# A fused pre-norm decoder block: experts by 128-token tiles, with the first experts' weights and the router lead-in prepared inside the last mixing batches

### What does this kernel compute?

```python
x = x + attention(layernorm(x))                      # 16 heads of 32, relative positions
x = x + gelu_tanh(layernorm(x) @ ctx.T) @ ctx        # per batch; ctx is 722 x 512
# third block: 8 experts of width 256, top 2
y = layernorm(x)
logits = unit(y) @ unit(centroids).T + y @ w_route.T
gates = softmax(where(logits >= second_largest(logits), logits, -inf))
h = gelu(einsum('bsd,edh->bseh', y, w1) + b1)        # exact gelu
expert_out = einsum('bseh,ehd->bsed', h, w2) + b2    # all 8 experts are computed
x = x + einsum('bse,bsed->bsd', gates, expert_out)
```

### What was edited?

The expert block works by 128-token tiles, 25 in all, in 7 groups of 3, 4, 4, 4, 4, 4 and 2 tiles, without regard to the batches. `up` is as before with 384, 512 or 256 tokens as columns. `down` now takes the hidden activations of one tile as weights and the 512 output columns of `w2` as moving data, 6 matmuls for one expert and tile, into one of three output buffers (`p_o`); the result has tokens on partitions. VectorE multiplies it by the gate, which is now one scalar per partition, and adds it into `acc`, which is loaded with the residual; the last expert's addition writes the tile to be stored. ScalarE computes the GELU twice, once into the high part and once in full; VectorE subtracts for the low part. `gate_rows`, the four output banks, their copy, the transposes back and the final additions are gone. The weights have three raw buffers; 12 pieces (three experts) are loaded and split, and the router's weights, the first group's tokens, their normalization, transposes and routing are worked on, in the mixing steps from i = B - 4 to i = B. The mixing block's raw output weight now lies in a context buffer, so the second batch's context load waits for its split. The diff, cut:

```diff
--- before.py
+++ after.py
...
 FC = E * EF // P
+TB = 4
+TILES = (3, 4, 4, 4, 4, 4, 2)
 MAX_REL = 512
+RAW = 3
+PRE = 3
+NPC = 4 * E
+GHI, GLO, GHI2, KG = 0, 32, 64, 96
 SCALE = float(HD) ** -0.5
...
-        phase_mix(nc, sem, x, ctx_n, ctx_t, wo_t, bo, ident, gate, npow, eps, first, norm, experts_load, q_d, k_d, v_d,
+        w_raw = outer.enter_context(nc.sbuf_tensor("p4_w_raw", [P, 3, DC * EF // 2], F32))
+        norm = ExpertNorm(nc, sem, outer, x2_d, ident, npow, eps, arena[0:E, 2912:2912 + D])
+        weights = ExpertWeights(nc, sem, outer, w1, w2, w_raw)
+        router = ExpertRouter(nc, sem, outer, norm, cent, w_route, b1, b2, arena[0:4 * E, 2912:2912 + D],
+                              arena[0:KG, 2400:2400 + D])
+        phase_mix(nc, sem, x, ctx_n, ctx_t, wo_t, bo, ident, gate, npow, eps, first, norm, weights, router, q_d, k_d, v_d,
                   mem_d, rel_d, x2_d)
-        phase_experts(nc, sem, w1, b1, w2, b2, w_raw, ident, npow, norm, arena, x2_d, out)
+        phase_experts(nc, sem, w_raw, ident, norm, weights, router, arena, out)
 
...
+class ExpertWeights:
...
+    def room(self, ctx, start, stop):
+        n = stop - start
+
+        def sb(name, shape):
+            return ctx.enter_context(self.nc.sbuf_tensor(f"p4_{name}_{start}", shape, F32R))
+
+        self.parts.append((start, stop, (sb("w1_hi", [P, n, DC, EF]), sb("w1_lo", [P, n, DC, EF])),
+                           (sb("w2_hi", [P, n, FC // E, D]), sb("w2_lo", [P, n, FC // E, D]))))
...
+    def load(self, sp, n):
+        if n >= RAW:
+            m = n - RAW
+            sp.wait_ge(self.lo_ok[m % 2], m // 2 + 1)
+        sp.dma_start(self.raw(n), self.source(n)).then_inc(self.ld[n % RAW], DMA)
+
+    def hi(self, act, n):
+        act.wait_ge(self.ld[n % RAW], DMA * (n // RAW + 1))
+        self.nc.scalar.activation(self.split_to(n)[0], self.raw(n), ACT.Copy).then_inc(self.hi_ok, 1)
+
+    def low(self, eng, n):
+        hi, lo = self.split_to(n)
+        eng.wait_ge(self.hi_ok, n + 1)
+        eng.tensor_tensor(lo, self.raw(n), f32(hi), ALU.subtract).then_inc(self.lo_ok[n % 2], 1)
+
+
...
         cn = [sb(f"cn{n}", [P, CC, D]) for n in range(2)]
...
@@ -822,8 +1060,13 @@
         def there(b):
             return not isinstance(b, int) or 0 <= b < B
 
-        def final(i):
-            return isinstance(i, int) and i == B
+        def left(i, n):
+
+            return isinstance(i, int) and i == B - n
+
+        def early(i):
+
+            return range((i + 3 - B) * 3, (i + 4 - B) * 3) if isinstance(i, int) and i >= B - 3 else ()
 
         def steps(eng, step, split=None):
...
                 step(j * 2, 0)
                 step(j * 2 + 1, 1)
-            for i in range(B - 2, B + 1):
+            for i in range(B - 4, B + 1):
                 step(i, i % 2)
 
         def turn(b, par):
...
+                        sp.wait_ge(wolo_ok, 1)
                     sp.dma_start(ct[par][:], row(ctx_t, b).rearrange("(n p) c -> p n c", p=P)).then_inc(ld_ct[par], DMA)
...
@@ -897,12 +1142,15 @@
                     for move, b in ((load_qk, i + 3), (load_rel, i + 3), (lambda b: load_ct(b, 1 - par), i + 1),
                                     (store_x2, i - 1), (load_v, i + 2), (load_mem, i + 2),
                                     (lambda b: load_cn(b, 1 - par), i + 1), (load_x, i + 2)):
-                        if move is load_x and isinstance(i, int) and i == B - 2:
+                        if move is load_x and left(i, 4):
                             sp.wait_ge(st_x2, DMA * GB)
-                            norm.load(sp, 0)
-                            experts_load(sp)
+                            norm.load(sp, g0)
+                            router.load(sp)
                         if there(b) and not (isinstance(b, int) and b == 0 and move in (load_v, load_mem, load_x)):
                             move(b)
+                    if isinstance(i, int) and B - 4 <= i < B:
+                        for n in range(3 * (i + 4 - B), 3 * (i + 5 - B)):
+                            weights.load(sp, n)
 
                 for n in range(REL_PLACES):
                     sp.wait_ge(sem(f"p2_st{n}"), DMA * len(range(n, REL_STORES, REL_PLACES)))
...
                                                     ALU.mult).then_inc(prob_ok, 1)
-                    if final(i):
+                    if left(i, 4):
+                        router.zeros(pool)
+                    if left(i, 3):
                         norm.centroid_power(pool)
-                        norm.scale(pool, 0)
+                        norm.scale(pool, g0)
+                    if left(i, 2):
+                        norm.unit(pool, g0)
...
+                    for n in early(i):
+                        if n % 2:
+                            weights.low(nc.gpsimd, n)
 
                 pool.wait_ge(ld_bo, DMA)
...
             def _(act):
                 def step(i, par):
-                    if final(i):
+                    if left(i, 3):
                         norm.centroid_squares(act)
-                        for b in range(GB):
-                            norm.hi(act, 0, 0, b, p_n[b])
-                        for b in range(GB):
-                            norm.square(act, 0, b)
+                        router.bias_hi(act)
...
+                    if left(i, 1):
+                        router.weights_hi(act, p_o)
+                        for t in range(TILES[0]):
+                            norm.hi(act, g0, t, p_n[t])
                     b = i + 2
                     if there(b):
                         act.wait_ge(nmax_ok, b + 1)
...
+                    for n in early(i):
+                        weights.hi(act, n)
 
                 def split():
...
-                    if final(i):
+                    if left(i, 3):
                         for half in range(2):
-                            norm.moments(dve, 0, half)
-                            if half == 0:
-                                norm.centroid_max(dve)
-                        norm.normalize(dve, 0)
+                            norm.moments(dve, g0, half)
+                        norm.centroid_max(dve)
+                        router.bias_low(dve)
+                    if left(i, 2):
+                        norm.normalize(dve, g0)
+                        norm.norm_max(dve, g0)
                         norm.centroid_scale(dve)
+                    if left(i, 1):
+                        router.weights_low(dve, p_o)
+                        for t in range(2):
+                            norm.lo(dve, g0, t, p_n[t])
...
-                    if final(i):
-                        for b in range(GB):
-                            norm.lo(dve, 0, 0, b, p_n[b])
+                    if left(i, 1):
...
+                    for n in early(i):
+                        if n % 2 == 0:
+                            weights.low(nc.vector, n)
 
...
+                def before_down(i):
+                    if left(i, 1):
+                        pe.wait_ge(x1_ok, B)
+                        router.weights_t(pe, p_o)
+                        pe.wait_ge(ptev_ok, HG * B)
+                        for t in range(2):
+                            norm.transpose(pe, g0, t, p_n[t])
+                    if left(i, 0):
+                        pe.wait_ge(router.lgt_ok, 1)
+                        router.logits_t(pe, g0, p_pt[1])
+
+                def after_down(i):
+                    if left(i, 1):
+                        pe.wait_ge(norm.xtlo_ok, 1)
+                        norm.transpose(pe, g0, 2, p_n[2])
+
+                def after_up(i):
+                    if left(i, 1):
+                        pe.wait_ge(router.cwlo_ok, 1)
+                        router.route(pe, g0, p_o)
 
                 def step(i, par):
...
-        w2_hi, w2_lo = sb("w2_hi", [P, FC, D], F32R), sb("w2_lo", [P, FC, D], F32R)
-        b1_col = sb("b1_col", [P, FC])
...
+        acc = arena[:, 0:TB * D].rearrange("p (t d) -> p t d", t=TB)
+        h = arena[:, TB * D:TB * (D + P)]
+        weights.room(ctx, PRE, E)
...
+        h_hi, h_lo = sb("h_hi", [P, 3, TB * P], F32R), sb("h_lo", [P, 3, TB * P], F32R)
+        o_sb = w_raw
+        p_o = [ps(f"po{n}") for n in range(3)]
         p_h = [ps(f"ph{n}") for n in range(2)]
...
+                def ffn(g, nxt):
+                    if nxt and not g.first:
+                        norm.load(sp, nxt)
+                    if g.first:
+                        for n in range(FIRST + RAW, NPC):
+                            weights.load(sp, n)
+                    for t in range(g.nt):
+                        sp.wait_ge(acc_ok, base(g) + turn(g, E - 1, t) + 1)
+                        sp.dma_start(rows(out_f, g, t), o_sb[:, t % RAW, :]).then_inc(st_o[t % RAW], DMA)
+                        if nxt and t < nxt.nt:
+                            load_acc(nxt, t)
+                    if nxt:
+                        for t in range(g.nt, nxt.nt):
+                            load_acc(nxt, t)
...
```

(193 more changed lines are left out.)

733 lines of the change are left out of this document (334 added, 399 removed).

### What does the profiler show before the change?

How to read it: one execution, slowest core, us unless ns; L and a number is a source line. 1 busy time by engine, 2 the same in 40 slices (tenths; PEclk the granted TensorE clock), 3 DMA queues, 4 the chain that set the end, 5 groups by cost and what they waited for, 6 DMA issues and landing times. The chain is left out here.

```text
span 1677.9 us, 28756 instructions
## 1 busy us (share of the span) xinstructions
PE 1539.8 (92%) x9992; PEld 1255.3 (75%) x9992; DVE 843.9 (50%) x1630; ACT 712.0 (42%) x1995; POOL 223.6 (13%) x296
## 2 busy tenths in 40 slices
PE   5999999846999999999999987999999999999997
PEld 4889998834555555555555545999999999999997
DVE  6877886424544444544444424554444454444342
ACT  4333433316676766766666724432222222222211
POOL 1000000003222232222322212310000000000000
PEclk9999999556999999999999997999999999999998
DMA  5434443786888788888788862321010111111010
GB/s 164 149 126 148 148 134 118 272 327 202 246 251 248 241 255 253 261 249 245 239 258 256 262 204 69 111 72 55 20 41 25 35 30 30 31 30 40 1 40 30
DMA packets 179828, 248.23 MB, mean 148 GB/s; under 512 B 76386, under 2 KB 105186, under 8 KB 179758
## 3 DMA queue, kind: packets, MB, share of 16 engines
q1 hardware_dynamic: 179758, 247.24, 46.9%
HBM read 180.86 MB, written 59.80 MB: 143 GB/s over the span
## 5 line engine op out<-in xcount | busy, mean ns | idle before, releaser
L1405 ACT ACTIVATE arena<-p_ph,p_b_col 128x400 f32<-128x400 f32 x128 | 76.2, 595 | 388.3 <-PE p_ph L55 388.1
L1505 DVE TENSOR_TENSOR arena<-arena,p_pg 128x400 f32<-128x400 f32 x128 | 73.0, 570 | 318.0 <-ACT arena L1405 315.2
L977 ACT ACTIVATE p_sc<-p_sc,p_nmax 100x100 f32<-100x100 f32 x512 | 185.5, 363 | 47.8 <-DVE p_nmax L1025 47.8
L53 PE MATMUL p_pout<-p_hg_hi,p_w_lo 128*128 128x400 f32 x512 | 183.2, 358 | 0.8 <-DVE p_hg_lo L1511 0.7
L1187 PE MATMUL p_px<-p_cn,p_gt 128*100 128x512 f32 (+1 forms) x384 | 180.1, 620 | 0.5 <-ACT p_gt L997 0.5
L53 PE MATMUL p_ph<-p_xnt_hi,p_w_lo 128*128 128x400 f32 x512 | 178.8, 349 | 0.0
L54 PE MATMUL p_ph<-p_xnt_lo,p_w_hi 128*128 128x400 f32 x512 | 177.9, 347 | 0.0
L55 PE MATMUL p_ph<-p_xnt_hi,p_w_hi 128*128 128x400 f32 x512 | 177.8, 347 | 0.0
L55 PE MATMUL p_pout<-p_hg_hi,p_w_hi 128*128 128x400 f32 x512 | 176.2, 344 | 0.0
L54 PE MATMUL p_pout<-p_hg_lo,p_w_hi 128*128 128x400 f32 x512 | 176.2, 344 | 0.0
L1163 PE MATMUL p_pup<-p_ct,p_xnt 128*100 128x360 f32 (+1 forms) x512 | 164.7, 474 | 0.0
(11 more groups left out here) (208 smaller groups left out, 3002.4 us busy)
## 6 DMA issues: line engine op xcount, KB each, us to landing
p_ct<-in_ctx_t SPq DMA_DIRECT2D x32, 1444.0 KB, 7.6
p_cn<-in_ctx_n SPq DMA_DIRECT2D x32, 1280.0 KB
rel_scratch<-p_rs SPq DMA_DIRECT2D x10, 2000.0 KB, 11.2
p_rel<-rel_scratch SPq DMA_DIRECT2D x128, 156.2 KB
p_w_raw<-in_w SPq DMA_DIRECT2D x32, 256.0 KB, 2.8
p_xt<-in_x SPq DMA_DIRECT2D x8, 800.0 KB
q_scratch<-p_q SPq DMA_DIRECT2D x8, 800.0 KB, 3.7
p_q_all<-p_q SPq DMA_DIRECT2D x32, 200.0 KB, 3.8
```

What stands on the lines that cost most here:

```text
L53: nc.tensor.matmul(out, w[1], x[0], start=first, stop=False)
L977: last = nc.scalar.activation(sc[:, h, :], sc[:, h, :], ACT.Exp, bias=nmax[:, h:h + 1], scale=SCALE, accum_out=sums[:, h:h + 1])
L1405: nc.scalar.activation(h[:, f % 2, :], p_h[f % 2][:, 0:GT], ACT.Gelu, bias=b1_col[:, f:f + 1]).then_inc(gelu_ok, 1)
L1505: nc.vector.tensor_tensor(h[:, f % 2, :], h[:, f % 2, :], p_g[:, 0:GT], ALU.mult).then_inc(mul_ok, 1)
```

### How fast was the old version?

| | before |
|---|---|
| time, median of 3 runs | 1685.28 us (1683.7 to 1686.97) |
| profiled execution: time, span | 1679.68 us, 1677.9 us |
| TensorE matmul busy | 1539.8 us (92%) |
| TensorE weight load busy | 1255.3 us (75%) |
| VectorE busy | 843.9 us (50%) |
| ScalarE busy | 712.0 us (42%) |
| GpSimd busy | 223.6 us (13%) |
| mean granted TensorE clock | 0.952 |
| VectorE add of a 100x512 bank and the residual (L1498), one | 0.69 us |
| ScalarE GELU of 128x400 (L1405), one | 0.595 us |

### What was predicted before the run?

TensorE's instruction stream was taken to bound the expert stage, a chain of small steps its two ends; 25 + 6 + 13 + 9 - 3 - 6 = 44 us gave 1641 us, between 1626 and 1660, faster with chance 0.94.

### What happened to the run time?

Run time went down by 2.3%.

The changed kernel takes 1645.59 us (median; 1643.21 to 1647.76) against 1684.59 us before: ratio 0.9771, 95% interval 0.9756 to 0.9787, 39 us less.

What follows compares the result with a forecast made beforehand.

Steps and rivals of the forecast that it cites:

- Expert stage, forecast 25 us less: Expert stage: 64 gate matmuls (11.7 us) and 112 output transposes ahead of the tail (13 us) go, together 25 us.
- The two large products cost the same, to some 3 us: Expert stage: 3,072 matmuls of 400 columns cost what 2,544 wider ones do, to some 3 us.
- 6 us for the first group's wait for weights: Expert stage, first group: it waits for weights through two raw buffers; 6 us given as gain.
- 6 us of waits for a bank: Expert stage: each tile's 1.4 us of `down` needs a free bank of three; 6 us of cost.
- the forecast's way to slower: Expert stage: VectorE's late additions idle TensorE 0.3 us at each of 200 tile turns, 60 us, near 1701 us; slower 0.04.
- Seam, forecast 13 us less: Last mixing product to experts' output: of 23.7 us, 11 us left, a gain of 13.
- The first two `up`, given 4.4 us: Seam: the first two `up` stay and take 4.4 us.
- Tail, forecast 9 us less: After the last product: of 13 us, one addition and one store, some 4 us, remain; a gain of 9.
- About 3 us of routing and transposes moved into mixing: Mixing: routing and transposes moved there cost about 3 us.

### Why was the prediction right, and which of its steps missed?

The forecast was 1641 us from a gain of 44; the kernel takes 1645.6, a gain of 39 from 1684.6. The main cause of the gain is the one it named: in the expert stage TensorE's instruction stream sets the time, and the change takes the 64 gate matmuls and the transposes of the output out of it. With the gate matmuls and three quarters of the transposes taken out of the old kernel alone, the stage was 24.3 us shorter; with the whole change it is 25.0 us shorter. It isn't right in every step: one cost was missed by 21 us, and a gain that nobody forecast hid about half of that. That the total came within 5 us is partly luck.

- **Expert stage, forecast 25 us less (25 for removed work, 6 for the weights, 6 back for waits): measured 25.0** (625.0 to 600.0 us). The removed work alone was tried on the old kernel. Without its 64 gate matmuls the stage was 13.2 us shorter (11.7 said) and the kernel took 1667.35 us beside 1683.26; with three of four transposes back gone too, another 11.1 us and 1655.19 us. These two are 24.3 us and carry the outcome; what the fourth would add was not tried. The sum came out although its smaller terms did not: the next three points have them. By the distances of the starts in the two traces, 64 gate matmuls at 0.183 us, 112 transposes at 0.109 us, 10.6 us for wider products and 9 us against them for waits come to 25.5 us.
- **"The two large products cost the same, to some 3 us": under-sized.** In the new trace 512 columns take 0.228 us, 384 take 0.174 and 256 take 0.118. So 2,160, 192 and 192 of them are 548.5 us, against 559.1 us for 3,072 of 400 at 0.182: 10.6 us less. A nanosecond in the 0.182 is 3 us of this. The forecast had 0.23 us from two rows 0.92 us apart, too short a stretch to show 1% of a matmul, and its own two figures, 0.455 and 0.449 ns a column, already give 7 us for the 1.23 million columns, not 3. The Trainium skill, "TensorE: Matmul & The Clock Gate", section "Wait — 56ns, not 53.3ns?", states a start-to-start distance of columns over 2.4 GHz plus about 2.5 ns, or 215.7 ns for 512. This trace differs: 228 ns, with a weight load ahead of each matmul, and the measurement decides. What is left beyond the columns over 2.4 GHz is here 228 - 213 = 15 ns, and that is what fewer, wider matmuls save. At 1.2 GHz the same section has columns over the clock and nothing added. The trace agrees: 384 columns start 0.32 us apart.
- **"6 us for the first group's wait for weights": the loss was there, its reason is open.** In the kernel before the first group lost 6.1 us by the distances of its starts and the second 0.4; after, the first loses 1.6. TensorE's listed waits there are mostly for VectorE and none for a weight piece; ScalarE, in order, stood 25.8 us for weight pieces in that group, and the runs don't show how much of this reached TensorE. Loading pieces early is not what mended it: with all pieces loaded after mixing, through three raw buffers as well, the stage from the first output on was 596.6 us, against 596.9 with twelve pieces split ahead. The early pieces saved 11.1 us ahead of the first output, and nothing behind it.
- **"6 us of waits for a bank": measured 15.9 us, from 6.5 before, so 9 more.** They come not tile by tile but at the change of group, where VectorE, in order, makes the low part of the next hidden slice before it adds the first bank: at one such change that subtraction began at 1411.45, the addition at 1412.06, and TensorE stood until 1412.80. The mechanism of the forecast's way to slower, VectorE's additions late for the banks (1701 us), is real, and the third bank is what holds it off: with two banks the same kernel took 1693.59 us, 48 us more.
- **Seam, forecast 13 us less: 12.0** (23.6 to 11.6 us). The block change stayed at 4.2 us. The first two `up`, given 4.4 us, took 7.4, as their first 15 matmuls ran at 1.2 GHz, 0.32 us apart.
- **Tail, forecast 9 us less: 9.7** (13.0 to 3.3 us).
- **"About 3 us of routing and transposes moved into mixing": the step that failed.** The last mixing steps grew by 24.0 us (76.5 to 100.5). The forecast priced the moved work on TensorE and asked nothing of the engines that had to wait for its data. ScalarE stood 18.5 us, and TensorE 16.3 us behind it, for 16 KB of routing weights, 8.0 us until they were issued and 10.4 us in the queue behind 3.5 MB of context and tokens, and the clock fell to 1.2 GHz meanwhile. With those constants loaded at the start of mixing these steps took 9.5 us less and the kernel took 1641.55 us; with the tokens early as well they took 0.7 us less again (1640.02 us). Without the twelve pieces of expert weights in mixing they took 4.3 us less and, with the loads early, 4.8 us less. Some 9 us remain with neither: 5.4 us in which TensorE is busy, with 25 more matmuls at a mean clock of 0.92 in place of 0.96, and 3.6 us in which it is idle. So the moved matmuls themselves were priced near enough, at 3 us; the waits around them were not. Whether the last 3.6 us are the router's and the normalization's own work on VectorE and GpSimd, or transfers that are pushed back in their turn, the runs don't part.
- **Not forecast: mixing up to batch 27 of its 32, ahead of all moved work on TensorE, was 11.2 us faster in the profiled execution**, with the same TensorE instructions. Most of it goes with the clock, by the windows of before and then of after (length, busy us (x instructions) of TensorE, its weight loads, VectorE, ScalarE, GpSimd, then granted clock, DMA share, GB/s):

```profile
423.00:900.00 477.00, 442.24 (x3247) 260.15 (x3245) 220.28 (x424) 321.88 (x1125) 131.24 (x175) 0.98 0.80 249
```

```profile
423.00:900.00 477.00, 445.64 (x3323) 262.40 (x3323) 229.75 (x436) 330.78 (x1162) 132.20 (x176) 1.00 0.82 256
```

The granted clock is 0.98 and 1.00, and 76 more matmuls fit in the same time. Step by step in the kernel before (length, TensorE busy, clock, DMA share, GB/s), idle time comes first and the lower clock behind it:

```profile
441.91:460.22 18.31, 17.32 (x133) 1.00 0.81 248
478.58:497.79 19.21, 17.32 (x132) 1.00 0.81 252
497.79:518.19 20.40, 18.30 (x133) 0.94 0.83 262
518.19:538.61 20.42, 19.43 (x132) 0.90 0.83 256
538.61:556.93 18.32, 17.34 (x132) 1.00 0.80 248
```

The clock fell as TensorE waited 1.75 us for VectorE's normalized rows; one step on that wait was 0.54 us (timeline before):

```profile
516.13 0.92 PE L1152 MATMUL p_pxt<-ident,p_xn 100*128 100x100 f32 x4 [1.75 <-DVE p_xn L1078]
...
537.53 0.56 PE L1152 MATMUL p_pxt<-ident,p_xn 100*128 100x100 f32 x4 [0.54 <-DVE p_xn L1078]
```

Ahead of batch 27 this happened five times before and once after, each time at or within 2 us behind such a wait of 1.5 to 2.0 us, and TensorE spent 23.8 and 3.4 us at 1.2 GHz. Half of the difference, 10.2 us, is about what was gained; another 3.3 us are idle time, and this loop began 1.7 us later in the new kernel. The three traces of kernels with the old expert block reached batch 27 after 939.8, 939.8 and 936.5 us, the six with the new one after 928.2 to 935.1 us. So it is not one lucky execution, but why these waits are shorter in the new kernel is open; nothing in the change touches this loop's TensorE work. It is worth 1 to 12 us, and without it the forecast would have been too low by that much more.

### What carries over to other kernels?

Work moved off the critical path into an earlier stage must be priced on every in-order engine that it passes, with the transfer it waits for: load small constants long before a stage with a busy DMA queue, and let the engine that feeds TensorE meet only data that has landed. Here that gave back 10 us of the 24 and 4 to 6 us of the time. When a stage is bound by TensorE's stream, count its instructions: choosing which operand is the weight so that the result comes out in the layout of the store removed the transposes and turned a gate matmul into a scalar per partition. A ring of output banks is sized by what the emptying engine has to do first, not by busy times alone: an addition of 0.75 us beside a product of 1.4 us looked safe with two banks, but VectorE, in order, also has the subtractions of the hidden slices, and two banks cost 48 us.

### What did the runs show of the hardware?

- A wait under TensorE's noted duration is not listed as idle: with two banks 39 us of waits were named from 1045 us on, while the stage was 44 us longer than one that had 16 us of waits itself. Only the distance between starts showed the rest: 0.42 us for 0.23 at a stop, and 0.34 for 0.23 behind it.
- A matmul of 256, 384, 400 and 512 columns with these operands starts 0.118, 0.174, 0.182 and 0.228 us after the last at 2.4 GHz: 11 to 16 ns above the columns over the clock.
- The granted clock can fall in the middle of a busy loop. In mixing, whose undisturbed steps are 18.3 us with TensorE busy for 17.3, the kernel before fell to 1.2 GHz five times in 27 steps, each time at or just behind a wait of TensorE of 1.7 to 2.0 us that is 0.54 us in an undisturbed step. The steps at such a fall took up to 20.4 us (clock 0.90 over the step).
